# Raw score rows in padded, 64-byte chunks in DRAM, with one row written twice

## What was changed

A DRAM buffer becomes 128 chunks of 2576 floats (10,304 bytes, 161 times 64), one for each partition. A chunk holds the partition's four rows (2052 floats) and, behind them, a copy of the first row of the next partition (513 floats). The write is three DMAs in place of two: floats 0 to 1023 of each partition, the 127 copied rows of 2052 bytes, and floats 1024 to 2051. The read takes 2048 floats of each chunk, from float 512 - 4p of chunk p on. The two waits for the write count 48 in place of 32.

```diff
+CHUNK = 2576
+FIRST = 1024
...
-        raw_dram = [nc.dram_tensor(f"raw_{i}", [S * ROW], F32).ap() for i in range(RING)]
+        raw_dram = [nc.dram_tensor(f"raw_{i}", [P, CHUNK], F32).ap() for i in range(RING)]
...
-                        for t in range(0, T, 2):
-                            sp.wait_ge(raw_copied, n * T + (t + 2))
-                            sp.dma_start(raw_dram[slot].rearrange("(p t m) -> p t m", p=P, m=ROW)[:, t:t + 2, :],
-                                         raw[:, k % 2, t:t + 2, :]).then_inc(raw_written[slot], 16)
+                        flat = raw[:, k % 2, :, :].rearrange("p t m -> p (t m)")
+                        sp.wait_ge(raw_copied, n * T + 2)
+                        sp.dma_start(raw_dram[slot][:, 0:FIRST], flat[:, 0:FIRST]).then_inc(raw_written[slot], 16)
+                        sp.dma_start(raw_dram[slot][0:P - 1, T * ROW:(T + 1) * ROW], flat[1:P, 0:ROW]).then_inc(raw_written[slot], 16)
+                        sp.wait_ge(raw_copied, n * T + T)
+                        sp.dma_start(raw_dram[slot][:, FIRST:T * ROW], flat[:, FIRST:T * ROW]).then_inc(raw_written[slot], 16)
...
-                        sp.wait_ge(raw_written[slot], turn(b, k, 1) * 32 + 32)
+                        sp.wait_ge(raw_written[slot], turn(b, k, 1) * 48 + 48)
...
                         sp.dma_start(score[:, slot, :, :],
-                                     raw_dram[slot][S:S + S * S].rearrange("(p t m) -> p t m", p=P, m=S)
+                                     raw_dram[slot].rearrange("p c -> (p c)")[S:S + P * (CHUNK - T)]
+                                     .rearrange("(p c) -> p c", p=P)[:, 0:T * S].rearrange("p (t m) -> p t m", m=S)
                                      ).then_inc(shifted_read[slot], 16)
...
-                    act.wait_ge(raw_written[(k - 2) % RING], turn(b, k, 2) * 32 + 32)
+                    act.wait_ge(raw_written[(k - 2) % RING], turn(b, k, 2) * 48 + 48)
```

## The computation

```python
def _relative_shift(emb):                       # emb: b, h, 512, 512
    b, h, l1, l2 = emb.shape
    padded = jnp.concatenate([jnp.zeros((b, h, l1, 1), emb.dtype), emb], axis=-1)
    padded = padded.reshape(b, h, l2 + 1, l1)
    return padded[:, :, 1:, :].reshape(b, h, l1, l2)

AC = jnp.einsum('bihd,bjhd->bhij', q + u, k)
BD = _relative_shift(jnp.einsum('bihd,jhd->bhij', q + v, p))
attn = jax.nn.softmax((AC + BD) / math.sqrt(d), axis=-1)
```

## The kernel as it stood

| | before |
|---|---|
| median of 3 runs (lowest to highest) | 1033.78 us (1027.26 to 1035.78) |
| the profiled execution: its time, its span | 1036.45 us, 1034.5 us |
| busy share of the span: PE, DVE, ACT, POOL | 82%, 70%, 64%, 13% |
| DMA: bytes, mean rate, share of 16 engines' span (queue q1) | 316.61 MB, 306 GB/s, 90.3% |
| chain that ended last: PE, DMA, ACT, DVE | 49%, 20%, 11%, 11% |
| in that chain: wait for the query loads, wait for the raw writes | 13%, 6% |
| starts of the copies of raw scores, first to last (128 units) | 34.3 to 965.1 us |

### Profiler output for the unedited kernel

The page is one execution under the profiler, slowest core; times in us unless marked ns, Lnnn a source line. Parts: engine busy times, 40 slices in busy tenths (PEclk is TensorE's granted clock), DMA queues, the critical chain, the costliest instruction groups (busy, mean ns, idle before and its releaser), DMA issues.

```text
span 1034.5 us, 15657 instructions
## 1 busy us (share of the span) xinstructions
PE 845.6 (82%) x4844; PEld 538.9 (52%) x4844; DVE 721.6 (70%) x2101; ACT 658.6 (64%) x1166; POOL 131.0 (13%) x355
## 2 busy tenths in 40 slices
PE   2478878987898988989799878988789887998966
PEld 0355545554564545655366545655456454664535
DVE  5277646876767768778587768678588776776844
ACT  3357646775766657667576657667676766765543
POOL 5102000230121101220011201211012201101000
PEclk9879989999998989999899999999999998999968
DMA  6799999999999899999999999999999998999700
GB/s 122 264 358 344 339 339 350 348 343 353 301 348 315 293 346 319 338 306 343 316 339 326 310 353 307 339 332 301 345 332 332 307 353 305 343 330 322 259 0 21
DMA packets 89026, 316.61 MB, mean 306 GB/s; under 512 B 15728, under 2 KB 17392, under 8 KB 72560
## 3 DMA queue, kind: packets, MB, share of 16 engines
q1 hardware_dynamic: 85968, 314.96, 90.3%
q10 hardware_dynamic: 2976, 0.66, 0.3%
HBM read 165.88 MB, written 149.68 MB: 305 GB/s over the span
## 4 chain that ended last, share of the span: by engine, by line
PE 49%; DMA 20%; ACT 11%; DVE 11%; SPq 4%; issue 4%; POOL 0%; DVEq 0%; ACTq 0%; POOLq 0%
PE act_ps L1133 14%; DMA q_rows<-q_split 13%; PE pv_ps L1151 10%; PE ac_ps L1117 7%; PE act_ps L1105 7%; DMA raw<-raw 6%; ACT raw L602 4%; PE aux_ps L1036 4%; ACT prob_t L610 4%; DVE stats L720 2%; PE aux_ps L1024 2%; SPq L368 2%; DVE score L813 2%; DVE score L803 1%; ACT hid L639 1%
## 5 line engine op out<-in xcount | busy, mean ns | idle before, releaser
L610 ACT ACTIVATE prob_t<-act_ps 128x512 f32<-128x512 f32 x512 | 288.2, 603 | 169.7 <-PE act_ps L1133 161.6
L602 ACT ACTIVATE raw<-act_ps 128x512 f32<-128x512 f32 x512 | 271.2, 608 | 157.3 <-PE act_ps L1105 152.8
L813 DVE TENSOR_SCALAR score<-score,row_max 128x512 f32<-128x512 f32 x512 | 240.1, 489 | 185.6 <-PE ac_ps L1117 124.7
L1133 PE MATMUL act_ps<-ident,score 128*128 128x128 f32 x2048 | 303.8, 283 | 55.5 <-DVE score L813 45.1
L803 DVE CUSTOM_DVE_ANT_0 score<-ac_ps,score 128x512 f32<-128x512 f32 x512 | 340.5, 683 | 10.6 <-DMA score<-raw 10.6
L1133 PEld LDWEIGHTS act_ps<-ident,score 128*128 128x128 f32 x2048 | 247.1, 145 | 163.8 <-issue 78.6
L1117 PE MATMUL ac_ps<-k_rows,q_rows 128*128 128x512 f32 x512 | 239.2, 498 | 20.2 <-DVE row_max L803 16.0
L1105 PE MATMUL act_ps<-pos_rows,q_rows 128*128 128x512 f32 x512 | 170.5, 436 | 49.6 <-DMA q_rows<-q_split 49.6
L1105 PEld LDWEIGHTS act_ps<-pos_rows,q_rows 128*128 128x128 f32 x512 | 95.5, 201 | 133.8 <-issue 61.7
L1151 PE MATMUL pv_ps<-prob_t,v_cols 128*32 128x512 f32 x1024 | 143.3, 635 | 0.8 <-ACT prob_t L610 0.8
L1117 PEld LDWEIGHTS ac_ps<-k_rows,q_rows 128*128 128x128 f32 x512 | 95.7, 197 | 53.8 <-DVE row_max L803 42.3
(11 more groups left out here) (117 smaller groups left out, 573.6 us busy)
## 6 DMA issues: line engine op xcount, KB each, us to landing
raw<-raw SPq DMA_DIRECT2D x256, 513.0 KB, 5.9
score<-raw SPq DMA_DIRECT2D x128, 1024.0 KB, 8.8
q_rows<-q_split SPq DMA_DIRECT2D x128, 128.0 KB, 7.5
q_split<-split SPq DMA_DIRECT2D x32, 256.0 KB, 5.8
k_rows<-k_split SPq DMA_DIRECT2D x256, 32.0 KB, 6.5
k_split<-split SPq DMA_DIRECT2D x16, 256.0 KB, 6.7
x_prep<-L_attn_x SPq DMA_DIRECT2D x9, 256.0 KB, 6.1
x_post<-L_attn_x SPq DMA_DIRECT2D x7, 256.0 KB, 6.3
```

What stands on the lines that cost most here:

```text
L602: nc.scalar.activation(raw[:, k % 2, it, 1:ROW], act_ps[it][:], ACT.Copy).then_inc(raw_copied, 1)
L610: nc.scalar.activation(prob_t[:, prob_slot((k - LAG_EXP) % H), jt, :], act_ps[jt][:], ACT.Exp, scale=SCALE).then_inc(exp_done, 1)
L813: nc.vector.tensor_scalar(s, s, row_max[:, c:c + 1], None, ALU.subtract).then_inc(shifted_max, 1)
L1133: last = nc.tensor.transpose(act_ps[jt][:, it * P:(it + 1) * P], score[:, slot, it, jt * P:(jt + 1) * P], ident[:])
```

## On the chip

New time over old: 2.191, so slower.

The kernel after takes 2260.72 us (median, 2259.61 to 2264.29) where the kernel before took 1032.53 us with the run beside it: a ratio of 2.191, 95% interval 2.183 to 2.199. The profiled execution took 2260.98 us with a span of 2259.0 us.

What follows compares the result with a forecast made beforehand. It took the DMA queue, 97 to 99% busy, as the bound: 0.45 us a unit net DMA time, about 0.2 us into spare time, leaves 0.25 to 0.3 us, 128 times, some 34 us: 1068 us, range 1005 to 1115.

Steps and rivals of the forecast that it cites:

- The queue is the limit, with 0.2 us a unit to spare: Steady state: DMA engines busy 97 to 99%, about 0.2 us spare in a 7.29 us unit; added DMA time lengthens it.
- At these rates the copied rows cost 0.64 to 0.87 us a unit: Write of 127 copied rows, 261 KB a unit, priced at 300 to 410 GB/s: 82 to 111 us over 128 units.
- The third issue on SyncE: The added DMA issue a unit on SyncE: claimed to fall into SyncE's waits and cost nothing.
- Alignment gives little: Raw write of 1051 KB, 2.56 us at 410 GB/s: a tenth faster saves 0.23 us; read back given no gain.
- The strongest other side: Steady-state reads held up by off-boundary writes: alignment saves over 1.2 us a unit, less 0.75; some 985 us; faster: chance 0.23.
- The net of 34 us: Whole kernel: 0.45 us a unit net DMA time, about 0.2 absorbed, 0.25 to 0.3 on the path, 128 times.
- the middle price of 0.75 us: Copied rows' DMA time a unit, taken as 0.75 us within 0.64 to 0.87 us.

## Review

### Why the prediction was wrong

The main cause is the count of the copied rows: 127 rows, a prime number, were moved by one DMA engine instead of sixteen. In the trace of the kernel after, the queue stands at about 25 GB/s and a DMA share of 0.06, one sixteenth, for some 7 us of the unit looked at; the 261 KB take some 10.4 us at that rate. Meanwhile the next DMA issue on SyncE is held up for 12.1 us in the median, and the rest of the unit's DMAs stand behind it. A unit went from 7.29 us to 16.7 us, 9.4 us more, and 128 times 9.4 is 1203 of the 1228 us by which the time rose. With 128 rows written in place of 127, the kernel took 1056.14 us; with the transfer of 127 rows alone added to the kernel before, into a buffer that nobody reads, it took 2303.75 us; with 122 and 5 rows, where the share is that of two engines, it took 1553.4 us. The packets under 512 bytes agree: against the kernel before there are 1, 16 and 7 more a unit with 127 rows, with 128, and with 122 and 5, one for each engine if 122 rows use two and 5 rows five.

The Trainium skill, page "DMA: Bandwidth & Descriptors", section "Why a DMA increments its semaphore by 16 and not by 1", states that the number of engines is the largest up to 16 that divides the slowest (outermost) dimension of both sides, and that 127 partitions go to one. These runs agree: share 0.06 with 127 rows, 0.13 to 0.14 with 122.

Point by point:

- **The queue is the limit, with 0.2 us a unit to spare.** Right in the main for the kernel before. With the copied rows spread over all engines the DMA share was 0.97 to 1.02 over stretches of 100 us. DMA time, the share times the span, was 92.6% of 1060.3 us with 128 rows copied in every unit, and 88.6% of 1016.5 us with rows copied in the first four units alone: 0.65 us for each of the other 124 units. It lengthened a unit by 0.30 us, about half of that.
- **"At these rates the copied rows cost 0.64 to 0.87 us a unit."** This is the step that failed. It priced 261 KB at the rate of transfers that use all sixteen engines (300 to 410 GB/s), and never asked whether this one would. For rows that are spread the price holds, as the 0.65 us with 128 rows shows; at 25 GB/s it is 10.4 us, twelve to sixteen times as much. The count 127 stood in the prediction itself, as a number of packets.
- **"The third issue on SyncE falls into its waits and costs nothing."** Wrong with 127 rows. The issue that follows the short transfer lasted 12.1 us in the median, 0.7 us with 128 rows, and the read back and the loads of queries and keys stand behind it in SyncE's order. Whether another issuing engine would have let those pass was not tried.
- **Alignment gives little, some 0.23 us a unit if the write rose by a tenth.** The size was about right: with the copied rows left out of all but four units, the new layout took 0.26 us a unit less DMA time (88.6% of 1016.5 us against 90.3% of 1034.5 us) and 1019.43 us against 1039.95, 0.16 us a unit. The place was not, since the write alone was no faster for it (401 GB/s at a share of 1.01, against 410 at 1.01); that the size came out is partly luck.
- **The strongest other side, reads held up by writes off their boundaries, down to 985 us.** At most a small part of it can be so: in the mixed stream the layout alone moved some 351 GB/s a full share instead of 335, 5% and not the 22% that 410 GB/s would be. That the boundaries did even this was not shown.
- **The net of 34 us, for a time of 1068 us.** With 128 rows, where the engines are those that the prediction priced, the rows cost 36.7 us, the layout gave back 20.5 us, and the sum was 16.2 us (4 to 22 us by the interval of the ratio), half of the forecast. With 127 rows its term for the copied rows was too small by almost 10 us a unit. Two of its sums were loose besides: the middle price of 0.75 us less 0.23 us is 0.52 us and not 0.45, which makes 1075 us, and 1.2 us less 0.75 us, 128 times, makes 976 us and not 985. Neither matters beside the 10 us.

### What to carry to other kernels

Before pricing a DMA by its bytes, look at the count of its outermost dimension and find the largest number up to 16 that divides it: in these runs 1 for 127 rows, 2 for 122 and 16 for 128. Price the transfer with that many engines, at about 25 GB/s each here. A transfer of "all partitions but one" is the trap, and one row more, into a place where it does no harm, is the way out: 1056 us in place of 2261. That repairs the change without making it pay, since the kernel before took 1040 us beside it (ratio 1.0121, interval 1.0034 to 1.0209). In a profile the sign is a chain full of DMA while the DMA share is low, with stretches at 0.06 or 0.13.

### What the runs showed of the hardware that was not expected

- A transfer on one engine moved about 25 GB/s with packets of 2052 bytes, on two engines 53 to 55 GB/s.
- The cost does not stay in the transfer: the next DMA's issue on SyncE took 12.1 us in the median behind 127 rows, 5.4 us behind 122, 0.7 us behind 128. In the first unit, with little queued ahead, it took 5.0 us behind 127. What it waits for in the queue was not separated from the work that the one engine has to do besides, and stays open.
- TensorE's clock went down with it. TensorE sat idle from 1011 to 1015 us in one unit, the granted clock fell from 1.00 to 0.50 (1.2 GHz) there and was still at 0.50 when work came back. Over the execution the mean was 0.717 after and 0.942 before, and TensorE's busy time rose from 845.6 to 1061.6 us for the same instructions. With 3% of the chain on TensorE this did not set the time.
